# Moving the gate ranking and the end of the trailing group by one step in a woven decoder kernel

### What is the reference?

```python
x = x + L0_attn(layernorm(x), ...)              # A: causal attention on random features
x = x + L0_xattn(layernorm(x), ctx_512, ...)    # B: cross attention over 361 context rows
h = layernorm(x)                                # L0_ffn works on h
h1 = layernorm(h, ln1_scale, ln1_shift)
h = h + attention(h1, wq, wk, wv, wo, bo)       # C: 16 heads of 16, causal
h2 = layernorm(h, ln2_scale, ln2_shift)         # D: the gate of the experts
scores = h2 @ gate_w                            # 8 experts
topk_scores, topk_idx = top_k(scores, 2)
x = x + h + moe(h2, softmax(topk_scores), topk_idx)
```

### Which lines change?

Step counts below are those of behind, counted from 1 within its 40.

- On TensorE and ScalarE the two transposes of D and their evictions move from steps 37 and 38 to 36 and 37; the two gate score steps move on TensorE and VectorE from 39 and 40 to 38 and 39. An empty step goes to the end of each list.
- On VectorE the first part of `route` moves from step 8, after the two evictions of the C values, to step 5, ahead of them. The second part moves from the second step of the attention (n == 1) to the first (n == 0).
- On TensorE `ahead` moves from n == 1 to n == 0.

```diff
 # TensorE, attend
-                    if routed and n == 1:
+                    if routed and n == 0:
                         ahead(g - 1)
 # TensorE, behind
                 yield
                 yield
-                yield
                 for h in range(2):
                     turn_pe(e, "D_", g, h, "hTp", 4 + 2 * h, xd, ("D_xn", 1))
                     yield
                 for h in range(2):
                     scores_pe(e, "D_", g, h, wv("D_gate", DC), 5 + 2 * h)
                     yield
+                yield
 # ScalarE, behind
-                for _ in range(6):
+                for _ in range(5):
                     yield
                 for h in range(2):
                     turn_act(e, "D_", g, h, "hTp", "hT", 4 + 2 * h, hT, "D_s", "D_b")
                     yield
-                for _ in range(2):
+                for _ in range(3):
                     yield
 # VectorE, attend
-                    if n == 1:
+                    if n == 0:
                         next(ways, None)
                     yield
 # VectorE, behind
+                next(ways, None)
                 yield
                 for h in range(2):
                     W(e, "C_vp", g, 1, h)
                     inc(e.tensor_scalar(c_v[:, own(h), :], tokens(5 + 2 * h), 1.0, None, ALU.mult), "C_v")
                     yield
-                next(ways, None)
                 yield
                 yield
                 yield from attend(g, ways)
...
                 yield
-                yield
                 for h in range(2):
                     scores_dve(e, "D_", g, h, g_s[:, own(h), :], 5 + 2 * h)
                     yield
+                yield
```

### What did one profiled run look like?

The page is one execution under the profiler, slowest core; times in us unless marked ns, Lnnn a source line. Parts: engine busy times, 40 slices in busy tenths (PEclk is TensorE's granted clock), DMA queues, the critical chain, the costliest instruction groups (busy, mean ns, idle before and its releaser), DMA issues.

```text
span 1655.7 us, 24783 instructions
## 1 busy us (share of the span) xinstructions
PE 1284.8 (78%) x7936; PEld 884.6 (53%) x7936; DVE 941.2 (57%) x2020; ACT 567.4 (34%) x1717; POOL 412.6 (25%) x528
## 2 busy tenths in 40 slices
PE   2678879888784999942659888599786897886987
PEld 1555655655542566621347654377453675545755
DVE  4465563653623333337667675767757685676852
ACT  2236436345361222201226422255113461133630
POOL 1133234324343000027522112221123212032100
PEclk9698968969885999975869999699897898986999
DMA  9510100560105111111225210243101441004501
GB/s 374 213 47 1 37 11 18 209 274 21 57 21 230 42 45 45 39 37 53 93 53 117 56 40 12 46 102 78 40 12 23 97 105 38 3 11 85 121 3 48
DMA packets 69693, 122.42 MB, mean 74 GB/s; under 512 B 25404, under 2 KB 55100, under 8 KB 68032
## 3 DMA queue, kind: packets, MB, share of 16 engines
q1 hardware_dynamic: 63936, 110.04, 21.9%
q0 software_dynamic: 5632, 10.77, 2.3%
HBM read 67.69 MB, written 53.07 MB: 73 GB/s over the span
## 4 chain that ended last, share of the span: by engine, by line
PE 38%; issue 32%; POOL 10%; DVE 8%; ACT 4%; POOLq 3%; DMA 3%; SPq 2%; DVEq 1%; another core or an unknown queue 0%; ACTq 0%
PE ps L1150 7%; PE ps L1169 3%; PE ps L1397 3%; PE ps L1323 2%; PE ps L1339 2%; PE ps L534 2%; PE ps L526 2%; POOL experts L1799 2%; PE ps L1309 2%; POOL headbd L682 2%; PE ps L1046 2%; ACT probs L1504 1%; PE ps L1068 1%; PE ps L1057 1%; PE ps L595 1%
## 5 line engine op out<-in xcount | busy, mean ns | idle before, releaser
L1645 ACT ACTIVATE probs<-ps,small 100x361 f32<-100x361 f32 x256 | 141.3, 557 | 95.1 <-DVE small L2367 90.5
L2367 DVE TENSOR_REDUCE small<-ps 100x2 f32<-100x722 f32 x128 | 115.6, 906 | 36.6 <-PE ps L1309 36.6
L1150 PE MATMUL ps<-every,xT_t 128*128 x256 | 122.9, 604 | 0.4 <-issue 0.4
L1397 PE MATMUL ps<-hT,experts 128*128 128x400 f32 x288 | 116.1, 554 | 1.2 <-DVE small L731 1.2
L1504 ACT ACTIVATE probs<-ps,small 100x100 f32<-100x100 f32 x256 | 84.4, 344 | 75.0 <-DVE small L2024 74.2
L1323 PE MATMUL ps<-cst,probs 100*121 100x100 f32 x768 | 103.8, 271 | 8.1 <-DVE probsT L2375 7.6
L1323 PEld LDWEIGHTS ps<-cst,probs 100*121 100x121 f32 x768 | 94.9, 185 | 21.5 <-issue 12.9
L2375 DVE TENSOR_SCALAR probsT<-ps 121x600 f32<-121x600 f32 x128 | 99.1, 774 | 9.1 <-PE ps L1323 9.1
L1339 PE MATMUL ps<-probsT,values_ 121*32 121x100 f32 x1536 | 90.8, 253 | 0.9 <-DVE probsT L2375 0.9
L1309 PE MATMUL ps<-k_stack,q_stack 96*100 96x362 f32 x256 | 81.8, 401 | 7.3 <-ACT probs L1645 5.6
L1199 PE MATMUL ps<-identb,xq 100*128 100x100 bf16 x128 | 13.6, 243 | 89.7 <-DVE y L2242 51.6
(11 more groups left out here) (327 smaller groups left out, 2860.7 us busy)
## 6 DMA issues: line engine op xcount, KB each, us to landing
k_stack<-key_d SPq DMA_DIRECT2D x192, 90.5 KB, 3.1
tok_d<-wt SPq DMA_DIRECT2D x1, 14848.0 KB, 45.6
res_d<-wt SPq DMA_DIRECT2D x1, 14848.0 KB, 42.5
every<-e_d SPq DMA_DIRECT2D x8, 1536.0 KB, 15.0
ctxT<-ctxT_d SPq DMA_DIRECT2D x8, 726.0 KB, 4.4
key_d<-k_hi SPq DMA_DIRECT2D x32, 181.0 KB, 2.7
key_d<-k_lo SPq DMA_DIRECT2D x32, 181.0 KB, 3.1
gates<-gate_d SPq DMA_DIRECT2D x28, 200.0 KB, 4.4
```

The costliest lines, as they stand in the source:

```text
L1150: ins = e.matmul(ps[:, 2 * i + t % 2, :], xT_t[:, t % 2, c, :], every[:, bass.ds(base + (i * DC + c) * HID0, HID0)], start=(c == 0), stop= ...
L1397: ins = e.matmul(bank(2 * i + j % 2, n=NT), w[:, c, :], hT[:, c, :], start=(c == 0), stop=(c == DC - 1))
L1645: ins = e.activation(f_e[:, n % 2, i, 0:LC], bank(2 * (n % 2) + i, S, LC), ACT.Exp, bias=h_nm[:, n % 2, i:i + 1], accum_out=h_sum[:, b, h: ...
L2367: inc(e.tensor_reduce(h_nm[:, n % 2, 0:2], ps[0:S, 2 * (n % 2):2 * (n % 2) + 2, 0:LC], AX, ALU.max, negate=True), "F_nm")
```

### What were the times without the change?

| | value |
|---|---|
| profiled execution | 1657.44 us |
| its span | 1655.7 us |
| mean granted TensorE clock over the span | 0.862 |
| busy over the span: PE (matmul) / DVE / ACT / POOL | 1284.8 / 941.2 / 567.4 / 412.6 us |
| woven pass g = 1, 211 to 324 us: PE / DVE / ACT / POOL busy | 96.23 / 62.64 / 52.04 / 43.16 us of 113 |
| granted clock in that pass | 0.82 |

### What was predicted before the run?

The prediction took the woven passes to be bound by order, each engine running its list in turn. Its terms, 4.5 + 2 x 0.5, gave about 5.5 us more, 1663 us, range 1649 to 1672.

### Did it help?

New time over old: 1.0102, so slower.

The changed kernel took 1664.94 us (median of 6 runs, 1656.53 to 1676.71), the kernel before 1653.41 us (median of 6, 1642.69 to 1657.61; the first three of them are those shown above). The ratio is 1.0102 with a 95% interval of 1.0066 to 1.0137: about 17 us slower. It is not the ratio of the two medians (1.0070, 11.5 us), as it takes in all 25 runs of the changed kernel, whose mean is 1668.35 us, against a mean of 1651.50 us before. The interval lies wholly above 1 and reaches to both sides of 1.01. The profiled execution took 1669.16 us, its span was 1667.4 us with a mean granted TensorE clock of 0.856 (before 1655.7 us and 0.862).

The account below looks back on a forecast made before the run.

Parts of the forecast that it names:

- End of a pass: L1016 of half 0, now behind the D transpose, waits until about 307.9: about 1.5 us lost in each of three passes, 4.5 us.
- nothing behind that wait has slack: At the end of a pass, the TensorE time that turns idle before L1016 is not made up for behind it.
- First part of route: VectorE, 2.85 us moved ahead of L1931 of half 1, which ends about 1.6 us later, more if GpSimd stretches the ranking.
- taking the ranking from its old place gains nothing: Nothing is gained where the first part of route stood, as the next eviction waits for the sine and its matmuls.
- Second part of route: 1.76 us on VectorE ahead of L1954 of half 1 falls into idle time at n == 0: about 1.7 us gained.
- the two moves of route nearly cancel: Both parts of route on VectorE together: a loss of 0 to 2 us in each of two passes.
- The way to a faster kernel: L1016 made up for, first part of route in idle time, 2.85 and 1.76 us off in two passes: about 1648 us.

### Why was the prediction right in its level and off in its difference?

The change made the kernel about 17 us slower (ratio 1.0102, interval 1.0066 to 1.0137). The main cause is the end of each of the three woven passes: the D transposes were put ahead of L1016 of half 0, matmuls of the cross attention over the context rows, in TensorE's list, so TensorE waited 2.65 us instead of 0.88 us for the normalised rows of D, and after this longer idle stretch its granted clock fell from 1.00 to 0.50 in six of the nine passes traced with that order. With this move alone the kernel took 13.5 us more (ratio 1.0082, interval 1.0049 to 1.0115). With seven unused matmuls put into that wait, everything else the same, the ratio was 1.0018 (0.9993 to 1.0042), and the end of every pass took 10.98 us at a clock of 1.00 instead of up to 16.8 us at 0.62. The second cause is the ranking of the experts, put in VectorE's list ahead of L1931 of half 1, the multiplication whose result TensorE's L941 waits for; alone it cost 10 us (ratio 1.0062, interval 1.0034 to 1.0089). By the overlap of the two intervals the order of the two causes is likely, not certain.

The forecast was 1663 us, and 1664.94 us was measured, but that closeness is partly luck: the forecast started from a median of 1657.44 us, where six runs gave 1653.41 us, and all 25 runs of the changed kernel have a mean of 1668.35 us. The forecast difference was 5.5 us and the measured one about 17 us. "Within 1%" was given 0.88; the point lies at 1.02%, with the interval on both sides of 1%.

- End of a pass, forecast: L1016 waits for the rows of D, 1.5 us lost in each of three passes, 4.5 us. The mechanism was right and the size wrong. Where the clock held, the end took 10.7 instead of 9.3 us, 1.4 us. What was missed is that idle time on TensorE is not only its own length: in the changed kernel's own trace one end took 16.86 us at a mean clock of 0.61 and another 11.56 us at 0.85. The step mis-sized is this term: 4.5 us forecast, 13.5 us measured with this move alone (8 to 19 us).
- That nothing behind that wait has slack: true; with this move and the unused matmuls the three ends together took 5.8 us more than before, near the forecast 4.5 us, so the plain cost of the order was sized about right and the clock was the missing term.
- First part of route, forecast: L1931 of half 1 ends 1.6 us later, more if GpSimd stretches the ranking. The "more" came true and should have been in the sum: beside GpSimd's L1691, two operations of 0.42 us took 1.31 and 1.15 us, and the ranking took 4.5 instead of 2.85 us. The kernel before already showed this, with L1931 at 1.17 us beside L1691 and 0.28 us away from it. TensorE's wait for L1931 in the pass g = 1 was 3.6 us instead of 0.3 us. Moved one step of early later, behind L1931, the ranking fell into VectorE's idle time and the loss against the kernel before fell from 17 to 8 us, with intervals that overlap. "GPSIMD Engine Reference" of the Trainium skill, section "Specifications", says that GpSimd shares its SBUF interfaces with VectorE, with contention for VectorE instructions in a 2-port perf mode or with two SBUF inputs; by that rule the operations of the ranking with two inputs are held up, and the trace agrees, 1.31 us against 0.42 us. They are not the only ones: L2049, a TENSOR_SCALAR with one tensor as input, took 1.18 us beside L1691 and 0.35 us in the median of its 16 instructions.
- That taking the ranking from its old place gains nothing: held. With only this part moved, L950 of half 1 still came 22.1 and 22.2 us behind L941 of half 1, against 21.9 us in both passes before.
- Second part of route, forecast: 1.7 us gained in each of two passes. In the changed kernel 1.3 us were gained in each between L941 and L950 of half 1. But the two parts are not independent, which the forecast did not see: with the second part and its matmuls moved alone, TensorE waited 3.25 us for the mask of the first part, and the ratio was 1.0012 (0.9988 to 1.0036), no gain.
- That the two moves of route nearly cancel, 0 to 2 us lost in each of two passes, 1 us in the sum: too low; from the trace it is 8.3 - 2.6 = 5.7 us in two passes.
- The way to a faster kernel, that both moves of route come off in full: it needed the first part to fill idle time, and it stood one step too early for that.

Open: which pass loses the clock differs from trace to trace (g = 0 and 1 with D's steps moved alone, g = 1 and 2 in the changed kernel), and three of the nine ends with the longer wait kept it, so the clock's share of the 17 us is an average and what decides it in one pass is not shown. Beyond the ends the unused matmuls helped little: from L935 to L941 of half 1 two passes took 25.0 us with them and 26.7 us without, in one trace of each.

### What carries over to other kernels?

Before moving a step ahead in an in-order list, look at what it will wait for and what now stands behind it: the price is the wait, plus the clock where the engine is TensorE. Here a TensorE gap that grew from 0.9 to 2.7 us cost up to 7.5 us; if the gap can't be avoided, cheap unused matmuls in it are a test of whether the clock is the cost, and here also a cure. Two parts of one dependence chain belong together: the second part of the ranking, moved alone, gained nothing that could be measured. And before VectorE's work is moved, look at what GpSimd does at its new place: an operation of 0.42 us took 1.31 us there.

### What did the hardware show that was not expected?

- The clock fell during a gap of 1.8 to 2.7 us, or within 1 us after it, in six of nine ends in three traces (1.77 us in pass g = 2, 2.6 to 2.7 us in the other two), and in none of nine ends with a gap of 0.9 us or less. Once down it could stay at 0.50 over many microseconds of unbroken work: in the changed kernel from 313 to 329 us, in the kernel with D's steps alone from 202 to 216 us. In another end of the changed kernel (pass g = 2) it was at 0.51 from 432 to 435 us and back at 1.00 from 435 us on.
- Adding 21 matmuls of no use, 3.2 us of work in each pass, made a kernel about 10 us faster (ratios 1.0082 and 1.0018).
- The same operation of VectorE took 0.42 us alone and 1.31 us beside a GpSimd operation; one with a single tensor as input took 0.35 us and 1.18 us.
